# Sparse attention's threshold search: three steps and sixteen candidates in place of six and eight, and the weights' transposes four scores later

## The chip, the cores and the metric

The kernel runs on one core of a Trainium2 chip, in one launch. The metric is the device time of that core in microseconds (us), the median of three runs. TensorE is written PE (its weight loads PEld), VectorE DVE, ScalarE ACT, GpSimd POOL, SyncE SP.

## What is computed

Two transformer layers over x of shape (4, 1024, 128), each an attention and a mixture of experts. The change lies in layer 1's attention, which adds a dense attention of 16 heads and a sparse one of one head. The sparse one, from the reference (b = 4, s = 1024, so kk = 204):

```python
QK = jnp.einsum('bqr,bkr->bqk', Q, K) / math.sqrt(R)
aw = jax.nn.softmax(QK, axis=-1)
kk = max(1, int(s * 0.2))
topv, topi = jax.lax.top_k(aw, kk)
sparse_attn = jnp.zeros_like(aw).at[bi, si, topi].set(topv)
sparse_attn = sparse_attn / (jnp.sum(sparse_attn, axis=-1, keepdims=True) + 1e-09)
sparse_output = jnp.einsum('bqk,bkd->bqd', sparse_attn, V)
```

Each of the 4 x 1024 rows keeps its 204 largest weights of 1,024.

## The kernel before, in words

The stage is `attend`. It goes over 4 batches x 4 groups = 16 groups. A group holds 4 heads of the dense attention and 2 tiles (t = 0, 1) of 128 rows of the sparse attention. Batch 0 is written out, batches 1 to 3 are a loop, and an `end` finishes the last group's sparse work.

**PE's order.** A group has 32 steps n. In step n PE makes one scores tile (`score`, L2414, two matmuls of 512 columns into one of two PSUM buffers), which ACT turns into `probs` (L2388); score n waits for the exponential of n - 2. Two of every four steps also carry four products of probabilities and values (`values`, L2431). Sparse work is hung on fixed steps by the tables `PE_AT`, `ACT_AT` and `DVE_AT`. All of it goes through one PSUM buffer, `misc_ps`, passed on by the semaphore `misc_used`. In PE's order: at n = 0 and 4 the sparse scores of this group's two tiles (`sparse_scores`, L2451); at 8 the transposes of the last group's dense result (`turn_out`, L2458); at 11 and 19 the transposes of the last group's sparse weights (`turn_weights`, L2465); at 15 and 23 their products with the values (`sparse_values`, L2472).

**ACT's order.** At steps 3 and 8 the sum of positive scores (`rows_excess`, L2352), at 12 and 20 the copy of the transposed weights out of PSUM (`keep_turned`, L2365), at 14 and 22 the exponential of the sparse scores (`rows_exp`, L2361).

**DVE's order in a group** (`body`, L2656). Every dependent instruction waits for the one before it (`step.settle()`):

1. `weigh` of the last group's tile 0 (L2594 to L2607): exponentials below the threshold `at` are kept in `junk`, `max` takes the eight largest of them (L2598), the one of rank 204 minus count is the cut (L2601), and weights below the cut become zero (L2607).
2. `keep_scores` of this group's tile 0 (L2525), which frees `misc_ps` for the scores of tile 1.
3. `keep_pv` (L2521): the last group's dense result out of PSUM. It waits for the products of its last key tile, which PE makes at n = 1 and 2 of this group.
4. `weigh` of the last group's tile 1, ending in L2621.
5. `keep_scores` of this group's tile 1. It frees `misc_ps` for `turn_out` at n = 8.
6. `start_search` of tile 0 (L2568 to L2571), `heads_out` of the last group (L2535 to L2550), `start_search` of tile 1.
7. Six `search` steps k = 0 to 5 (L2576 to L2586): count both tiles' elements at or above `at`, and move `at` in proportion to count - AIM. The small instructions compute the step and set it to zero where the count is already in the window. `keep_out` (L2557), which waits for `sparse_values`, stands behind step 1 (tile 0) and step 4 (tile 1); step 5 follows it.

The count has to end between TOP - 7 and TOP - 1 (TOP = 204). `doubts` at the end checks this and ties in all rows; if a row fails, `sparse_again` redoes the whole sparse attention with 26 rounds of `max` and `match_replace` for each tile.

Of the kernel before, what the change touches and what calls it, by code (L numbers as in the profile page):

```python
# [7 lines left out]
ALU = mybir.AluOpType  # L8
# [7 lines left out]
P = 128  # L16
B, T, C = 4, 1024, 128
NT = T // P
TILES = B * NT
# [2116 lines left out]
        a.clear_sems()  # L2136


SEARCH = 7

TRUST = (0.85, 0.8, 0.5, 0.5, 0.35, 0.35)
IN_MIN, IN_MAX = TOP - 7, TOP - 1
AIM = 0.5 * (IN_MIN + IN_MAX)

Z_TOP, DENSITY, MEAN_EXCESS = 0.8416, 0.2800, 0.3989423
# [3 lines left out]

PE_AT = (0, 4, 8, 11, 15, 19, 23)
ACT_AT = (3, 8, 14, 22, 12, 20)
DVE_AT = (1, 4)


def attend(nc, g, f, scratch):
# [10 lines left out]
    with ExitStack() as ctx:  # L2168
# [23 lines left out]
        gain = a.sb("gain", [P, len(TRUST), 2])  # L2192
        count = a.sb("count", [P, 2])
        off = a.sb("off", [P, 2])
        square = a.sb("off_squared", [P, 2])
        near = a.sb("near", [P, 2, 8])
        order = a.sb("order", [P, 8])
        pick = a.sb("pick", [P, 8])
        rank = a.sb("rank", [P, 2])
        cut = a.sb("cut", [P, 2])  # L2200
        nears = a.sb("nears", [P, TILES, 8])
        nearer = a.sb("nearer", [P, TILES, 8])
        ranks = a.sb("ranks", [P, TILES])
        cuts = a.sb("cuts", [P, TILES])
        wrong = a.sb("wrong", [P, TILES])
# [51 lines left out]
        with nc.Block() as block:  # L2257
# [43 lines left out]
            @block.gpsimd  # L2301
            def _(pool):

                def stage_values(b, group):
                    if group >= 2:

                        pool.wait_ge(pv_done, (b * GROUPS + group - 1) * NT)
                    pool.tensor_copy(  # L2308
                        v_pad[:, group % 2, :, :, 0:DH],
                        f.v[:, bass.ds(b * NT, NT), group * 32 : group * 32 + 32].rearrange("p n (h d) -> p n h d", d=DH),  # L2310
                    ).then_inc(v_staged, 1)

                def stage_keys(b):
                    pool.tensor_copy(keys[:], f.sparse_k[:, bass.ds(b, 1), :].rearrange("p b t -> p (b t)")).then_inc(keys_staged, 1)

                stage_keys(0)
                pool.iota(order[:], pattern=[[1, 8]], base=1, channel_multiplier=0, allow_small_or_imprecise_dtypes=True).then_inc(const_ready, 1)
                for k, part in enumerate(TRUST):
                    pool.memset(trust[:, k, :], part / (T * T * DENSITY * MEAN_EXCESS)).then_inc(const_ready, 1)
                pool.wait_ge(const_ready, 1 + len(TRUST))  # L2320
                stage_values(0, 0)
                pool.wait_ge(v_staged, 1)
                f.pads(pool, 1, pads_ready, 0)
                pool.tensor_tensor(gated[:], g.mods[1][:, :, GA * C : GA * C + C], bc(g.row("L1_attn_ln2_b"), B), ALU.mult).then_inc(gated_ready, 1)
                pool.wait_ge(gated_ready, 1)

                def gate(b, last):
                    rows = g.x[:, bass.ds(b * NT, NT), :]
                    pool.tensor_tensor(rows, rows, gated[:, bass.ds(b, 1), :].to_broadcast([P, NT, C]), ALU.add)
                    if not last:  # L2330
                        pool.wait_ge(misc_made, use(b, LAST, 1))
                        stage_keys(b + 1)
                    pool.wait_ge(pv_done, (b + 1) * GROUPS * NT)

                for group in range(1, GROUPS):
                    stage_values(0, group)
                gate(0, False)
                with pool.Fori(1, B - 1) as b:
                    for group in range(GROUPS):
                        stage_values(b, group)  # L2340
                    gate(b, False)
                for group in range(GROUPS):
                    stage_values(B - 1, group)
                gate(B - 1, True)
# [172 lines left out]
            def _(dve):  # L2517
# [55 lines left out]

                def search(step, k):

                    step(dve.tensor_scalar(off[:], count[:], -AIM, None, ALU.add))  # L2576
                    step.settle()
                    step(dve.tensor_tensor(square[:], off[:], off[:], ALU.mult))
                    step(dve.tensor_tensor(off[:], off[:], gain[:, k, :], ALU.mult))
                    step.settle()  # L2580
                    step(dve.scalar_tensor_tensor(out=off[:], in0=square[:], scalar=(AIM - IN_MIN + 0.5) ** 2, in1=off[:], op0=ALU.is_gt, op1=ALU.mult))
                    step.settle()
                    step(dve.tensor_tensor(at[:], at[:], off[:], ALU.add))
                    step.settle()
                    for t in range(2):
                        step(dve.tensor_scalar(junk[:], s[:, t, :], at[:, t : t + 1], None, ALU.is_ge, ALU.add, accum_out=count[:, t : t + 1]))  # L2586
                        step.settle()

                def weigh(step, b, group, t):

                    one = slice(t, t + 1)
                    half = group % 2
                    if t == 0:
                        step(dve.tensor_scalar(rank[:], count[:], -1.0, float(TOP), ALU.mult, ALU.add))  # L2594
                    dve.wait_ge(sparse_exp, (b * GROUPS + group) * 2 + t + 1)
                    step(dve.scalar_tensor_tensor(out=junk[:], in0=s[:, t, :], scalar=at[:, one], in1=e[:, t, :], op0=ALU.is_lt, op1=ALU.mult))
                    step.settle()
                    step(dve.max(near[:, t, :], junk[:]))  # L2598
                    step.settle()
                    step(  # L2600
                        dve.scalar_tensor_tensor(  # L2601
                            out=pick[:], in0=order[:], scalar=rank[:, one], in1=near[:, t, :], op0=ALU.is_equal, op1=ALU.mult, accum_out=cut[:, one]
                        )
                    )
                    step.settle()
                    step(
                        dve.scalar_tensor_tensor(  # L2607
                            out=e[:, t, :], in0=e[:, t, :], scalar=cut[:, one], in1=e[:, t, :], op0=ALU.is_ge, op1=ALU.mult, accum_out=w_sum[:, half, one]
                        )
                    )  # L2610
                    if t == 1:

                        tiles = bass.ds(b * NT + 2 * group, 2)
                        step(dve.tensor_copy(nears[:, tiles, :], near[:]))
                        step(dve.tensor_copy(ranks[:, tiles], rank[:]))
                        step(dve.tensor_copy(cuts[:, tiles], cut[:]))
                        step.settle()

                        step(dve.scalar_tensor_tensor(out=w_sum[:, half, :], in0=z[:], scalar=1e-9, in1=w_sum[:, half, :], op0=ALU.mult, op1=ALU.add))
                        step.settle()  # L2620
                        dve.reciprocal(w_sum[:, half, :], w_sum[:, half, :]).then_inc(w_ready, 1)  # L2621
                        dve.wait_ge(w_ready, b * GROUPS + group + 1)
                    else:
                        step.settle()

                def doubts(step):

                    step(dve.tensor_scalar(wrong[:], ranks[:], float(TOP - IN_MAX), None, ALU.is_lt))
                    step(dve.tensor_scalar(tied[:], ranks[:], 1.0, None, ALU.add))
                    step.settle()  # L2630
                    step(dve.scalar_tensor_tensor(out=wrong[:], in0=ranks[:], scalar=float(TOP - IN_MIN), in1=wrong[:], op0=ALU.is_gt, op1=ALU.max))
                    step(dve.tensor_tensor(nearer[:], bc(order[:], TILES), tied[:].unsqueeze(2).to_broadcast([P, TILES, 8]), ALU.is_equal))
                    step.settle()
                    step(dve.tensor_tensor(nearer[:], nearer[:], nears[:], ALU.mult))
                    step.settle()
                    step(dve.reduce_max(tied[:], nearer[:], AX.X))
                    step.settle()
                    step(dve.tensor_tensor(tied[:], tied[:], cuts[:], ALU.is_equal))
                    step.settle()
                    step(dve.scalar_tensor_tensor(out=tied[:], in0=cuts[:], scalar=0.0, in1=tied[:], op0=ALU.is_gt, op1=ALU.mult))  # L2640
                    step.settle()
                    step(dve.tensor_tensor(wrong[:], wrong[:], tied[:], ALU.max))
                    step.settle()
                    step(dve.reduce_max(f.doubt[:, 1:2], wrong[:], AX.X))
                    step.settle()
# [1104 lines left out]
```

## Time and profile before

| | |
|---|---|
| median of three runs | 1662.32 us (1657.58 to 1662.44) |
| the profiled execution, its own time | 1658.31 us |
| its span | 1656.2 us |
| PE, DVE, ACT, POOL busy, of the span | 77%, 64%, 57%, 25% |
| `probs` exponentials, L2388 | 512, 504.5 us |
| `search` counts, L2586 | 192, 245.6 us |
| first and last start of L2388 | 580.4 and 1279.2 us |

The last row gives where `attend` lies: about 580 to 1305 us of the span. A timeline row is: start, length, engine, line, operation, tiles, how many were merged, and in brackets how long the engine had been idle and what ended that.

### The profile page before, as it was taken

Reading aid. Unit: us, or ns where it says so; the run is one execution under the profiler, and the core shown is the slowest. Engines: PE = TensorE matmul, PEld = TensorE weight load, DVE = VectorE, ACT = ScalarE, POOL = GpSimd, SP = SyncE. Lnnn points to the kernel's source line nnn. Section 1 sums busy time; section 2 is a strip of 40 time slices with the busy share of each in tenths; the row PEclk is TensorE's granted clock in tenths of the full one; section 3 lists DMA queues with packets and bytes.
Section 4 is the critical chain, followed back from the end, with each engine's and each line's share of the span. In section 5 each row is a group of like instructions: output and inputs, shape, how many; then the busy total and the mean of one; then the engine's idle time right before and its main releaser. Section 6 shows DMA issues by size and latency. Waiting matters only on the chain. (4 is left out here: it accounts for less than half of the span.)

```text
span 1656.2 us, 26717 instructions
## 1 busy us (share of the span) xinstructions
PE 1268.5 (77%) x8120; PEld 793.3 (48%) x8121; DVE 1051.9 (64%) x2933; ACT 950.6 (57%) x1407; POOL 420.0 (25%) x462
## 2 busy tenths in 40 slices
PE   6997448687687589899989898989988596664651
PEld 4876348587684323333333333333333474563651
DVE  5563425456367678888898789888888386530212
ACT  4663313232246388888888787888888185432320
POOL 5255670624329220000000000000000003445333
PEclk9998679798789789999999999999999698776875
DMA  9700112221225622222222222221210131112222
GB/s 263 188 4 23 40 57 65 58 74 51 62 61 188 197 33 36 36 37 31 37 36 37 36 36 36 37 38 24 32 24 4 55 103 42 42 35 73 71 55 67
DMA packets 114780, 100.39 MB, mean 61 GB/s; under 512 B 10882, under 2 KB 99424, under 8 KB 114656
## 3 DMA queue, kind: packets, MB, share of 16 engines
q1 hardware_dynamic: 101256, 78.64, 20.1%
q0 software_dynamic: 8192, 16.79, 3.3%
q10 hardware_dynamic: 5208, 3.43, 0.8%
q8 instruction: 63, 1.03, 0.3%
q14 instruction: 61, 0.50, 0.1%
HBM read 54.51 MB, written 44.30 MB: 60 GB/s over the span
## 5 line engine op out<-in xcount | busy, mean ns | idle before, releaser
L2388 ACT ACTIVATE probs<-scores_ps 128x1024 f32<-128x1024 f32 x512 | 504.5, 1027 | 100.8 <-PE scores_ps L2414 97.0
L2414 PE MATMUL scores_ps<-q_pack,k_pack 64*128 64x512 f32 x1024 | 242.4, 498 | 57.6 <-ACT probs L2388 37.2
L2431 PE MATMUL pv_ps<-probs,v_pad 128*32 128x512 f32 x2048 | 284.7, 630 | 1.1 <-ACT probs L2388 1.1
L2414 PEld LDWEIGHTS scores_ps<-q_pack,k_pack 64*128 64x128 f32 x1024 | 97.5, 188 | 347.2 <-ACT probs L2388 267.3
L2586 DVE TENSOR_SCALAR_CACHE_REDUCE junk<-sparse_scores,at 128x1024 f32<-128x1024 f32 x192 | 245.6, 1279 | 6.9
L1401 PE MATMUL up_ps_experts<-x_t_experts,up_weights_now_experts 128*128 128x128 f32 x752 | 115.1, 302 | 74.8 <-DVE up_weights_now_experts L1308 54.6
L1379 ACT ACTIVATE hidden_experts<-pre_experts 128x512 f32<-128x512 f32 x94 | 59.3, 631 | 185.6 <-remote 80.3
L1401 PEld LDWEIGHTS up_ps_experts<-x_t_experts,up_weights_now_experts 128*128 128x128 f32 x752 | 102.5, 212 | 80.7 <-DVE up_weights_now_experts L1308 58.1
L2308 POOL COPY v_pad<-v 128x256 f32<-128x256 f32 (+1 forms) x16 | 6.2, 400 | 457.8 <-PE pv_ps L2431 457.6
L1408 PE MATMUL down_ps_experts<-weights_t,hidden_experts 128*128 x736 | 105.6, 291 | 0.0
L1313 DVE TENSOR_TENSOR pre_experts<-up_ps_experts,weights_t 128x512 f32<-128x512 f32 x94 | 64.6, 687 | 59.6 <-remote 32.5
L3495 ACT ACTIVATE hidden_tail<-up_ps_tail,weights_t 128x160 f32<-128x160 f32 x128 | 41.2, 393 | 103.0 <-remote 68.8
L1408 PEld LDWEIGHTS down_ps_experts<-weights_t,hidden_experts 128*128 128x128 f32 x736 | 98.1, 207 | 0.0
L3329 DVE TENSOR_SCALAR expert_out_t_tail<-down_ps_tail,weights_t,columns_tail 128x160 f32<-128x160 f32 x32 | 14.2, 442 | 128.9 <-remote 79.4
L3182 POOL DMA_INDIRECT expert_rows_dram<-expert_input_tail,send_to_tail x64 | 62.7, 979 | 126.4 <-DVE send_to_tail L3318 108.1
L3194 POOL DMA_INDIRECT picked_tail<-expert_rows_dram,pick_from_tail x64 | 60.5, 946 | 83.6 <-DMA expert_rows_dram<-expert_rows_now_tail 48.0
L1322 DVE TENSOR_TENSOR y_rows_experts<-down_ps_experts,down_bias 128x128 f32<-128x128 f32 x92 | 26.7, 290 | 84.5 <-remote 47.9
L3630 PE MATMUL down_ps_tail<-hidden_tail,down_tail 128*128 128x160 f32 x256 | 53.0, 363 | 34.5 <-issue 19.3
L2431 PEld LDWEIGHTS pv_ps<-probs,v_pad 128*32 128x32 f32 x2048 | 41.1, 109 | 71.0 <-issue 68.5
L3620 PE MATMUL up_ps_tail<-x_t_tail,up_tail 128*128 128x160 f32 x256 | 51.5, 348 | 25.4 <-ACT hidden_tail L3495 21.2
L2472 PE MATMUL misc_ps<-sparse_v,sparse_w_t 128*128 (+1 forms) x512 | 67.4, 286 | 2.2 <-ACT sparse_w_t L2365 2.2
L153 POOL DMA_INDIRECT expert_rows_dram<-expert_input,pick x64 | 62.3, 974 | 19.8 <-issue 18.4
(396 smaller groups left out, 2354.2 us busy)
## 6 DMA issues: line engine op xcount, KB each, us to landing
q_pack<-q_pieces_dram SPq DMA_DIRECT2D x120, 64.0 KB
k_pack<-k_pieces_dram SPq DMA_DIRECT2D x120, 64.0 KB
expert_rows_dram<-zeros SPq DMA_DIRECT2D x1, 6400.0 KB, 21.8
x_rows_experts<-expert_rows_dram SPq DMA_DIRECT2D x25, 256.0 KB
expert_rows_dram<-y_rows_experts SPq DMA_DIRECT2D x46, 128.0 KB
q_pieces_dram<-q_pieces_prep SPq DMA_DIRECT2D x8, 512.0 KB, 3.6
k_pieces_dram<-k_pieces_prep SPq DMA_DIRECT2D x8, 512.0 KB, 4.4
expert_rows_dram<-zeros SPq DMA_DIRECT2D x1, 2560.0 KB, 17.6
```

What stands on the lines that cost most here:

```text
L153: pool.indirect_dma_start(self.rows, bass.IndirectOffsetOnAxis(ap=g.pick0[:, b, k, n : n + 1], axis=0), self.h[:, b * NT + n, :], None).th ...
L1313: dve.tensor_tensor(pre[:, k % 2], up_ps[k % 2][:], up_bias(e).unsqueeze(2).to_broadcast([P, FC, P]), ALU.add).then_inc(pre_ready, 1)
L1379: act.activation(hidden[:, k % 2], pre[:, k % 2], ACT.Gelu).then_inc(hidden_ready, 1)
L1401: ins = pe.matmul(up_ps[k % 2][:, c, :], up_now[:, k % UNROLL, c, :], x_t[:, k % UNROLL, :], start=True, stop=True)
L1408: ins = pe.matmul(down_ps[k % 2][:, 0:C], hidden[:, k % 2, c, :], down_w(e, c), start=(c == 0), stop=(c == FC - 1))
L2388: act.activation(probs[:, kt % 2, 2 * pair : 2 * pair + 2, c * 512 : c * 512 + 512], scores_ps[n % 2][:].rearrange("p (h t) -> p h t", h=2 ...
L2414: ins = pe.matmul(scores_ps[n % 2][:, head * 512 : head * 512 + 512], k_pack[group % 2][rows, pair, kt * P : kt * P + P].bitcast(F32R), q_ ...
L2431: ins = pe.matmul(pv_ps[32 * j : 32 * j + 32, c, :], v_pad[:, group % 2, kt, j, :], probs[:, kt % 2, j, c * 512 : c * 512 + 512], start=(k ...
L2472: ins = pe.matmul(misc[:, 0:C], w_t[:, n, :], f.sparse_v[:, bass.ds(b * NT + n, 1), :].rearrange("p n c -> p (n c)"), start=(n == 0), stop ...
L2586: step(dve.tensor_scalar(junk[:], s[:, t, :], at[:, t : t + 1], None, ALU.is_ge, ALU.add, accum_out=count[:, t : t + 1]))
L3182: pool.indirect_dma_start(expert_rows.rows, bass.IndirectOffsetOnAxis(ap=send_to[:, b, k, n : n + 1], axis=0), n3[:, b % 3, n, :], None).t ...
L3194: pool.indirect_dma_start(picked[:, b % 3, k, n, :], None, expert_rows.rows[0 : B * SLOTS, :], bass.IndirectOffsetOnAxis(ap=pick_from[:, b ...
```

## The change

The search has three steps (SEARCH = 4) with the first three factors of before. A step no longer squares the distance or compares it: one instruction makes (count - AIM) x gain. The window is TOP - 15 to TOP - 1 and AIM its middle. `weigh` takes sixteen candidates: `max`, `match_replace` (the eight found are overwritten by -1), `max` again. Tables that hold candidates are sixteen wide. `PE_AT` has `turn_weights` at 15 and 23 and `sparse_values` at 19 and 27, each four later; `ACT_AT` has `keep_turned` at 16 and 24, `rows_exp` at 17 and 25. `DVE_AT` is (0, 2): `keep_out` of tile 1 stands behind the last search step.

```diff
-SEARCH = 7
-
-TRUST = (0.85, 0.8, 0.5, 0.5, 0.35, 0.35)
-IN_MIN, IN_MAX = TOP - 7, TOP - 1
+SEARCH = 4
+NEAR = 16
+
+TRUST = (0.85, 0.8, 0.5)
+IN_MIN, IN_MAX = TOP - (NEAR - 1), TOP - 1
...
-PE_AT = (0, 4, 8, 11, 15, 19, 23)
-ACT_AT = (3, 8, 14, 22, 12, 20)
-DVE_AT = (1, 4)
+PE_AT = (0, 4, 8, 15, 19, 23, 27)
+ACT_AT = (3, 8, 17, 25, 16, 24)
+DVE_AT = (0, 2)
...
-                    step(dve.tensor_scalar(off[:], count[:], -AIM, None, ALU.add))
-                    step.settle()
-                    step(dve.tensor_tensor(square[:], off[:], off[:], ALU.mult))
-                    step(dve.tensor_tensor(off[:], off[:], gain[:, k, :], ALU.mult))
-                    step.settle()
-                    step(dve.scalar_tensor_tensor(out=off[:], in0=square[:], scalar=(AIM - IN_MIN + 0.5) ** 2, in1=off[:], op0=ALU.is_gt, op1=ALU.mult))
+                    step(dve.scalar_tensor_tensor(out=off[:], in0=count[:], scalar=-AIM, in1=gain[:, k, :], op0=ALU.add, op1=ALU.mult))
                     step.settle()
                     step(dve.tensor_tensor(at[:], at[:], off[:], ALU.add))
...
-                    step(dve.max(near[:, t, :], junk[:]))
+                    step(dve.max(near[:, t, 0:8], junk[:]))
+                    step.settle()
+                    step(dve.match_replace(junk[:], near[:, t, 0:8], junk[:], -1.0))
+                    step.settle()
+                    step(dve.max(near[:, t, 8:NEAR], junk[:]))
```

DVE, from `keep_out` of tile 1 to the end of `weigh` of tile 0, before:

```order
L2557 SCALAR_TENSOR_TENSOR sparse_out_tile<-misc_ps,w_sum,src_tile 128x128
L2576 TENSOR_SCALAR off<-count 128x2
L2578 TENSOR_TENSOR off_squared<-off 128x2
L2579 TENSOR_TENSOR off<-off,gain 128x2
L2581 SCALAR_TENSOR_TENSOR off<-off_squared,off 128x2
L2583 TENSOR_TENSOR at<-at,off 128x2
L2586 TENSOR_SCALAR junk,count<-sparse_scores,at 128x1024 x2
L2594 TENSOR_SCALAR rank<-count 128x2
L2596 SCALAR_TENSOR_TENSOR junk<-sparse_scores,at,sparse_exp 128x1024
L2598 MAX near<-junk 128x8
L2601 SCALAR_TENSOR_TENSOR pick,cut<-order,rank,near 128x8
L2607 SCALAR_TENSOR_TENSOR sparse_exp,w_sum<-sparse_exp,cut 128x1024
```

The same place now:

```order
L2557 SCALAR_TENSOR_TENSOR sparse_out_tile<-misc_ps,w_sum,src_tile 128x128
L2589 TENSOR_SCALAR rank<-count 128x2
L2591 SCALAR_TENSOR_TENSOR junk<-sparse_scores,at,sparse_exp 128x1024
L2593 MAX near<-junk 128x8
L2595 MATCH_REPLACE junk<-near,junk 128x1024
L2597 MAX near<-junk 128x8
L2600 SCALAR_TENSOR_TENSOR pick,cut<-order,rank,near 128x16
L2606 SCALAR_TENSOR_TENSOR sparse_exp,w_sum<-sparse_exp,cut 128x1024
```

The search step that stood between `keep_out` and `weigh` is gone, and `weigh` has two instructions over 1,024 elements more.

PE, from `turn_out` (L2458) to the first `turn_weights` (L2465), before:

```order
L2458 MATMUL misc_ps<-ident,pv 128x128 x8
L2414 MATMUL scores_ps<-q_pack,k_pack 128x512 x2
L2431 MATMUL pv_ps<-probs,v_pad 32x512 x4
L2414 MATMUL scores_ps<-q_pack,k_pack 128x512 x2
L2431 MATMUL pv_ps<-probs,v_pad 32x512 x4
L2414 MATMUL scores_ps<-q_pack,k_pack 128x512 x2
L2465 MATMUL misc_ps<-ident,sparse_exp 128x128 x8
```

And now:

```order
L2458 MATMUL misc_ps<-ident,pv 128x128 x8
L2414 MATMUL scores_ps<-q_pack,k_pack 128x512 x2
L2431 MATMUL pv_ps<-probs,v_pad 32x512 x4
L2414 MATMUL scores_ps<-q_pack,k_pack 128x512 x2
L2431 MATMUL pv_ps<-probs,v_pad 32x512 x4
L2414 MATMUL scores_ps<-q_pack,k_pack 128x512 x6
L2431 MATMUL pv_ps<-probs,v_pad 32x512 x4
L2414 MATMUL scores_ps<-q_pack,k_pack 128x512 x2
L2431 MATMUL pv_ps<-probs,v_pad 32x512 x4
L2414 MATMUL scores_ps<-q_pack,k_pack 128x512 x2
L2465 MATMUL misc_ps<-ident,sparse_exp 128x128 x8
```

Four scores and two sets of value products now stand ahead of the first transpose of the weights; the same four are missing between the last `sparse_values` and the next group.

## Rows read from the trace of the kernel before

**Rows 1.** Windows view: stretch, length, busy us of each engine, clock, DMA
```profile
800.00:1000.00 200.00, 178.11 (x1164) 72.06 (x1160) 173.00 (x462) 167.82 (x190) 5.13 (x6) 0.97 0.22 35
```
**Rows 2.** Waits in 600 to 1300: us in total, times, longest
```profile
PE misc_ps L2458 <- DVEq L2527: 30.6, 15, 3.2
...
DVE rank L2594 <- issue: 6.4, 2, 3.3
```
**Rows 3.** Timeline of PE: first and last `turn_out` inside the loop of groups
```profile
632.02 1.09 PE L2458 MATMUL misc_ps<-ident,pv 128*128 128x128 f32 x8 [1.53 <-DVEq L2527]
...
1248.73 1.09 PE L2458 MATMUL misc_ps<-ident,pv 128*128 128x128 f32 x8 [1.65 <-DVEq L2527]
```
**Rows 4.** Timeline of PE: one group
```profile
902.25 2.05 PE L2472 MATMUL misc_ps<-sparse_v,sparse_w_t 128*128 x16
...
966.17 0.72 PE L2414 MATMUL scores_ps<-q_pack,k_pack 64*128 64x512 f32 x4
...
970.62 0.72 PE L2414 MATMUL scores_ps<-q_pack,k_pack 64*128 64x512 f32 x4
...
982.62 1.09 PE L2458 MATMUL misc_ps<-ident,pv 128*128 128x128 f32 x8 [1.65 <-DVEq L2527]
...
986.92 1.09 PE L2465 MATMUL misc_ps<-ident,sparse_exp 128*128 128x128 f32 x8
...
1002.67 2.05 PE L2472 MATMUL misc_ps<-sparse_v,sparse_w_t 128*128 x16
...
1012.48 0.72 PE L2414 MATMUL scores_ps<-q_pack,k_pack 64*128 64x512 f32 x4
```
**Rows 5.** Timeline of DVE: a `keep_out`, a search step
```profile
904.54 0.35 DVE L2557 SCALAR_TENSOR_TENSOR sparse_out_tile<-misc_ps,w_sum,src_tile 128x128 f32<-128x128 f32 x1 [0.36 <-PE misc_ps L2472]
905.05 0.17 DVE L2576 TENSOR_SCALAR off<-count 128x2 f32<-128x2 f32 x1 [0.16 <-DVE sparse_out_tile L2557]
...
908.56 0.17 DVE L2576 TENSOR_SCALAR off<-count 128x2 f32<-128x2 f32 x1
...
912.07 0.17 DVE L2576 TENSOR_SCALAR off<-count 128x2 f32<-128x2 f32 x1
```
**Rows 6.** Timeline of DVE: from `weigh` of tile 0 to `keep_scores` of tile 1
```profile
975.21 1.23 DVE L2521 COPY pv<-pv_ps 128x1024 f32<-128x1024 f32 x1 [1.42 <-PE pv_ps L2431]
...
981.27 1.23 DVE L2525 TENSOR_SCALAR_CACHE_REDUCE sparse_scores<-misc_ps 128x1024 f32<-128x1024 f32 x1 [0.15 <-DVE w_sum L2621]
...
1011.01 0.17 DVE L2594 TENSOR_SCALAR rank<-count 128x2 f32<-128x2 f32 x1
...
1012.40 1.23 DVE L2598 MAX8 near<-junk 128x8 f32<-128x1024 f32 x1
1013.67 0.23 DVE L2601 SCALAR_TENSOR_TENSOR pick<-order,rank,near 128x8 f32<-128x8 f32 x1
...
1015.38 1.23 DVE L2525 TENSOR_SCALAR_CACHE_REDUCE sparse_scores<-misc_ps 128x1024 f32<-128x1024 f32 x1 [0.15 <-DVE sparse_exp L2607]
...
1017.07 1.23 DVE L2521 COPY pv<-pv_ps 128x1024 f32<-128x1024 f32 x1
1018.22 2.83 DVE L2596 SCALAR_TENSOR_TENSOR junk<-sparse_scores,at,sparse_exp 128x1024 f32<-128x1024 f32 x1
```
**Rows 7.** Timeline of PE: the `turn_out` of the next group and its `turn_weights`
```profile
1026.03 1.97 PE L2458 MATMUL misc_ps<-ident,pv 128*128 128x128 f32 x8 [3.20 <-DVEq L2527]
...
1033.21 1.09 PE L2465 MATMUL misc_ps<-ident,sparse_exp 128*128 128x128 f32 x8
```
**Rows 8.** Windows view of two us there; the third number from the end is the clock
```profile
1026.00:1028.00 2.00, 1.97 (x10) 1.64 (x10) 1.69 (x5) 1.10 (x2) 0.00 (x0) 0.50 0.54 74
```
**Rows 9.** Timeline of DVE and PE: the last group's rest
```profile
1289.71 1.97 PE L2465 MATMUL misc_ps<-ident,sparse_exp 128*128 128x128 f32 x8 [4.98 <-DVEq L2548]
...
1282.30 1.22 DVE L2521 COPY pv<-pv_ps 128x1024 f32<-128x1024 f32 x1 [0.71 <-PE pv_ps L2431]
...
1303.02 0.42 DVE L2632 TENSOR_TENSOR nearer<-order,tied 128x256 f32<-128x256 f32 x1
```

More of the change, by code:

```diff
@@ L2194, in attend @@
         off = a.sb("off", [P, 2])
[L2195 to L2198, printed above, removed]
+        near = a.sb("near", [P, 2, NEAR])
+        order = a.sb("order", [P, NEAR])
+        pick = a.sb("pick", [P, NEAR])
         rank = a.sb("rank", [P, 2])
         cut = a.sb("cut", [P, 2])
-        nears = a.sb("nears", [P, TILES, 8])
-        nearer = a.sb("nearer", [P, TILES, 8])
+        nears = a.sb("nears", [P, TILES, NEAR])
+        nearer = a.sb("nearer", [P, TILES, NEAR])
         ranks = a.sb("ranks", [P, TILES])
@@ L2316, in _ @@
                 stage_keys(0)
-                pool.iota(order[:], pattern=[[1, 8]], base=1, channel_multiplier=0, allow_small_or_imprecise_dtypes=True).then_inc(const_ready, 1)
+                pool.iota(order[:], pattern=[[1, NEAR]], base=1, channel_multiplier=0, allow_small_or_imprecise_dtypes=True).then_inc(const_ready, 1)
                 for k, part in enumerate(TRUST):
@@ L2631, in doubts @@
                     step(dve.scalar_tensor_tensor(out=wrong[:], in0=ranks[:], scalar=float(TOP - IN_MIN), in1=wrong[:], op0=ALU.is_gt, op1=ALU.max))
-                    step(dve.tensor_tensor(nearer[:], bc(order[:], TILES), tied[:].unsqueeze(2).to_broadcast([P, TILES, 8]), ALU.is_equal))
+                    step(dve.tensor_tensor(nearer[:], bc(order[:], TILES), tied[:].unsqueeze(2).to_broadcast([P, TILES, NEAR]), ALU.is_equal))
                     step.settle()
```

## The prediction

> **What bounds the kernel now.** I first read the windows view, to see how full each engine is in the stage that the change touches. In 200 us of it PE is busy 178 us, DVE 173 and ACT 168, at a granted clock of 0.97 [rows 1]. No engine is so full that its work alone sets the pace, so the second view is that of the waits. The long ones between PE and ACT belong to their two score buffers and are not touched. The one that is: PE waits 30.6 us in total, 15 times, ahead of `turn_out`, for DVE to free `misc_ps` by `keep_scores` of tile 1 [rows 2]. The third view is the timeline of one group, for the chain behind that wait. The group from 970.62 to 1012.48 took **41.86 us** [rows 4], 1.65 of them this wait; PE's own way round is therefore 40.21 us.
>
> DVE looks like a second pacemaker: it is busy 86% of the stretch [rows 1], and in one of two neighbouring groups it waits 1.42 us ahead of `keep_pv`, in the other not at all [rows 6]. So both rings, PE's and DVE's, are within some two us of each other, and what matters is in which order the pieces of DVE's work stand to PE's.
>
> **What is removed.** A search step is 3.51 us of DVE (908.56 to 912.07) [rows 5]. Three of six go, 10.5 us a group, and about half a us in each that is left, for its three small instructions less.
>
> **What is added.** `weigh` gets a second `max` and a `match_replace`, for each tile. `max` takes 1.27 us from its start to the next instruction's (1012.40 to 1013.67) [rows 6]. The trace has no `match_replace`. Its nearest row is that `max`, which reads the same 1,024 elements: not under 1.27, and two passes, 2.54, if it goes over the row twice. I take 1.37, a tenth more than `max` because it also writes the row back. Together **2.64 us for each `weigh`**, 5.3 a group; the ends are 2.54 and 3.81. The Trainium skill (VectorE: DVE Perf Modes, section on two Vector instructions with no wait between them) counts it as two instructions, a load of the values and the replacement; by a small DVE instruction of 0.17 us that would be 2.71 in place of 2.64.
>
> DVE's work thus falls by some 6.7 us a group. That is the number which suggests a gain. The rest of the sum is about where the work stands.
>
> **What is moved.** The product of tile 1's weights with the values goes from n = 23 to 27, and `keep_out` of tile 1 from ahead of the last search step to behind it, directly ahead of `weigh`. `keep_out` waits for that product. So everything that follows it on DVE, both `weigh`, both `keep_scores` and `keep_pv`, now starts only when PE has come to n = 27, and PE's `turn_out` waits for the last of it. That closes a ring, which I add up from rows.
>
> - PE, from `turn_out` to the end of tile 1's product: 982.62 to 1002.67 + 2.05 = 22.10 us [rows 4]. Four scores with two sets of products come in between, at 966.17 to 970.62 = 4.45 us [rows 4]. Sum 26.55. On ACT, `keep_turned` and `rows_exp` keep the same distance to PE's pieces within a score; I cost that at nothing, since PE's next two scores are covered by the 2.05 us of the product.
> - DVE, from that end to the next instruction behind `keep_out`: the product of 902.25 + 2.05 = 904.30 [rows 4] was followed at 904.54, and the next one came 0.51 later [rows 5]. Sum 0.75.
> - `weigh` of tile 0: 1011.01 to 1015.38 = 4.37, and 2.64. `keep_scores` to `keep_pv`: 1.69. `keep_pv` to the second `keep_scores`: 6.06, and 2.64 [rows 6]. From there to `turn_out`: 981.27 [rows 6] to 982.62 [rows 4] = 1.35. Sum 18.75.
>
> The ring is 26.55 + 0.75 + 18.75 = **46.05 us**, against 41.86: **+4.19 us a group**. It is the longer one: from the end of the product `keep_pv` can start on DVE after 0.75 + 4.37 + 2.64 + 1.69 = 9.45 us, while PE has its values ready after about 7.9: from the product's end at 1004.72 to the next group's start at 1012.48 it took 7.76 [rows 4], now 4.45 less, 3.31, and from a group's start at 970.62 [rows 4] to `keep_pv` at 975.21 [rows 6] 4.59. The same ring before had 4.45 us less on PE and one search step more, 46.05 - 4.45 - 5.28 + 3.51 = 39.83, and so was hidden behind the 41.86. This check is why I trust it. The search itself has slack now: two steps fit easily between the products at n = 19 and 27.
>
> Between the first and the last `turn_out` there are 14 such gaps (632.02 to 1248.73) [rows 3]: 14 x 4.19 = **+58.7**.
>
> **The clock.** Behind a wait of 3.20 us the granted clock is 0.50, the lower of its levels, 1.2 GHz [rows 8], and from `turn_out` to `turn_weights` it takes 1033.21 - 1026.03 = 7.18 us [rows 7] in place of 986.92 - 982.62 = 4.30 behind a wait of 1.65 [rows 4]: 2.88 lost. Now PE idles 46.05 - 40.21 = 5.8 us a group, a little of it at n = 4 and some 5 ahead of `turn_out`, so I expect the lower clock behind each. How often was it there before? The 14 gaps are 616.7 us, 14 x 41.86 is 586.0, and 30.7 is left. POOL accounts for 4 x 1.55 (an instruction of 2.83 us that otherwise takes 1.28, once a batch, beside POOL's sum over x) [rows 6], the two turns of the loop for about 3.3 each [rows 2], and the clock for what is left, at most 17.9. I take 2.4 a gap for the new kernel, under 2.88 since part of the slow time falls into the wait: 33.6, so **+16** (bounds 0 and 22). The Trainium skill (TensorE: Matmul & The Clock Gate, section on HAM oscillation) says that such repeated waits put every following burst at half clock and cost half the throttled time; by it the 6.7 us up to 1032.8 would cost 3.4 a gap, +30 in all. The row's 2.88 decides.
>
> **The ends.** The first `turn_out` comes 2.6 later, with a us of clock: +3.6. In the last group `keep_pv`, at 1282.30 [rows 9], was 33.57 behind the last `turn_out`, and will be 26.55 + 0.75 + 4.37 + 2.64 = 34.3: +0.7. The second `weigh` lies bare there, PE waiting 4.98 us for what follows it [rows 9]: +2.6. `doubts` has three instructions of 0.42 us over 256 elements [rows 9] that now have 512: +0.8. A us of clock: in all +5. The slowed instruction beside POOL comes some 2.6 us later against POOL's, which does not move, and may miss it: -5 (bounds 0 and -6.2).
>
> **Sum.** 58.7 + 16 + 3.6 + 5 - 5 = +78 on the profiled 1658.3 us. Its time is 4.0 below the median of the runs; adding 78 to the one and to the other gives 1736 and 1740, and I say 1737.
>
> **Rivals.**
> - *DVE's load decides* (faster). If the stage were paced by how much DVE has to do, 6.7 us a group would go; PE's own way round lets at most the wait of 1.65 and the clock behind it go, 14 x 1.65 and some 16, 39: 1621. For it speaks 86% and the group without a wait at `keep_pv`. Against it: `keep_out` in front of `weigh` and n = 27. The ring falls to 41.86 only if both additions together cost 5.28 - 4.19 = 1.09, that is under 0.55 us for each `weigh`; the second `max` alone is 1.27. 4%.
> - *The clock stays as it is*: the ring holds, no +16: 1721. The two waits of 1.65 and 3.20 bear out the opposite. 13%.
> - *`match_replace` takes two passes*: 1.17 more, 28 times, 33: 1770. Nothing in the trace bears on it. 10%.
> - *The search no longer converges* and `sparse_again` runs: 32 tiles x 26 rounds of some 2.6 us, about +2160: 3820. Following the code's arithmetic on the reference's own sparse scores, the counts after three steps lie between 192 and 201 in a window of 189 to 203, so 2%.
> - *Nothing measurable*, several small terms of mine being wrong together: 3%.
> - My forecast: 68%.
>
> **Range and chances.** Low: each ring half a us shorter (7 less), no clock term (16 less), nothing at the ends (9 less): 1705. High: `match_replace` in two passes, 1770, and a us more: 1771. About 0.3% is what a measurement of this kernel can tell from no change. Faster 0.04, same 0.03, slower 0.93.
>
> **What would show it.** Right: the `turn_out` starts some 48 us apart in place of 44; waits of about 5 us ahead of L2458, and clock 0.5 behind most of them; DVE less busy in sum, waiting ahead of `keep_out` of both tiles and no longer ahead of `keep_pv`; `match_replace` near 1.3 us. Wrong: DVE waiting at `keep_pv`, gaps of 42 us, or a stage after `attend` that runs at all.

## The result, and the profile after

The changed kernel takes 1724.97 us, median of 10 runs (1718.6 to 1729.54), against 1658.25 us for the kernel before in 10 runs of its own (1651.68 to 1662.64): ratio **1.0401**, 95% interval 1.038 to 1.0422. It is slower, by 67 us; the forecast was 1737. The profiled execution took 1720.99 us with a span of 1719.3, 63.1 more than the span before.

The first view is that of the windows: stretch, length, busy us of PE, PEld, DVE, ACT and POOL, clock, DMA. The first line is the stretch of [rows 1], the second runs from the first to the last `turn_out`.

```profile
800.00:1000.00 200.00, 166.85 (x1062) 67.36 (x1060) 133.37 (x289) 154.09 (x174) 4.50 (x6) 0.92 0.19 32
627.86:1302.82 674.96, 562.40 (x3585) 229.00 (x3585) 447.15 (x980) 521.61 (x589) 16.24 (x20) 0.92 0.18 30
```

DVE has 133 us of work in 200 where it had 173 [rows 1], so the change did take the load off it. The stretch between the two `turn_out` nevertheless grew from 616.71 us [rows 3] to 674.96. All three engines are less full than before; what got longer is a chain that goes round among them.

The waits from 600 to 1360, us in total, times, longest:

```profile
DVE sparse_out_tile L2557 <- PE misc_ps L2472: 165.8, 25, 9.5
...
PE misc_ps L2458 <- DVEq L2527: 81.2, 15, 5.9
...
DVE rank L2589 <- issue: 6.6, 2, 3.3
```

PE's wait ahead of `turn_out` was 30.6 us over 15 [rows 2]; it is 81.2 over 15 now. DVE in turn waits for PE's products ahead of `keep_out`. Neither is full and each waits for the other once or twice a group: that is what a ring looks like in a table of waits. (A ring here is a chain of work that starts at one engine's release of a buffer, goes round over the engines and comes back to the same release a group later. The longest ring sets the length of a group.) The timeline of PE has one turn of it (start, us, engine, line):

```profile
627.86 1.83 PE L2458 MATMUL misc_ps<-ident,pv 128*128 128x128 f32 x8 [4.12 <-DVEq L2527]
...
1012.85 1.97 PE L2458 MATMUL misc_ps<-ident,pv 128*128 128x128 f32 x8 [5.32 <-DVEq L2527]
...
1039.39 0.82 PE L2472 MATMUL misc_ps<-sparse_v,sparse_w_t 128*128 x5
1039.83 1.61 PE L2472 MATMUL misc_ps<-sparse_v,sparse_w_t 128*128 x13
...
1060.88 1.97 PE L2458 MATMUL misc_ps<-ident,pv 128*128 128x128 f32 x8 [5.78 <-DVEq L2527]
...
1302.82 1.97 PE L2458 MATMUL misc_ps<-ident,pv 128*128 128x128 f32 x8 [5.33 <-DVEq L2527]
```

and the timeline of DVE its other half:

```profile
1041.48 0.35 DVE L2557 SCALAR_TENSOR_TENSOR sparse_out_tile<-misc_ps,w_sum,src_tile 128x128 f32<-128x128 f32 x1 [4.03 <-PE misc_ps L2472]
1041.99 0.17 DVE L2589 TENSOR_SCALAR rank<-count 128x2 f32<-128x2 f32 x1 [0.15 <-DVE sparse_out_tile L2557]
...
1043.38 1.23 DVE L2593 MAX8 near<-junk 128x8 f32<-128x1024 f32 x1
1044.64 0.09 DVE L2595 MATCH_VALUE_LOAD junk<-near,junk 128x8 f32 x1
1044.72 1.21 DVE L2595 MATCH_REPLACE8 junk<-near,junk 128x1024 f32<-128x1024 f32 x1
1045.96 1.23 DVE L2597 MAX8 near<-junk 128x8 f32<-128x1024 f32 x1
1047.22 0.23 DVE L2600 SCALAR_TENSOR_TENSOR pick<-order,rank,near 128x16 f32<-128x16 f32 x1
...
1048.95 1.23 DVE L2525 TENSOR_SCALAR_CACHE_REDUCE sparse_scores<-misc_ps 128x1024 f32<-128x1024 f32 x1 [0.15 <-DVE sparse_exp L2606]
...
1050.46 1.23 DVE L2521 COPY pv<-pv_ps 128x1024 f32<-128x1024 f32 x1
1051.60 1.70 DVE L2591 SCALAR_TENSOR_TENSOR junk<-sparse_scores,at,sparse_exp 128x1024 f32<-128x1024 f32 x1
...
1059.54 1.23 DVE L2525 TENSOR_SCALAR_CACHE_REDUCE sparse_scores<-misc_ps 128x1024 f32<-128x1024 f32 x1 [0.15 <-DVE w_sum L2620]
```

Round once: `turn_out` at 1012.85 to the end of tile 1's product, taken as 1039.39 + 2.05 = 1041.44, is 28.59 us on PE. From there to `rank` at 1041.99 is 0.55, and from `rank` to the next `turn_out` at 1060.88 is 18.89. The sum is 48.03, and `keep_pv` at 1050.46 has no wait in front of it any more, where it had up to 1.42 us [rows 6].

The clock behind the wait, by the windows view (the third number from the end):

```profile
1012.00:1014.00 2.00, 1.15 (x6) 1.15 (x7) 1.82 (x6) 1.15 (x2) 0.00 (x0) 0.50 0.51 65
1014.00:1016.00 2.00, 2.00 (x10) 0.91 (x12) 1.56 (x8) 0.41 (x1) 0.00 (x0) 0.50 0.02 5
1016.00:1018.00 2.00, 2.00 (x14) 0.34 (x10) 1.68 (x10) 0.78 (x2) 0.00 (x0) 0.71 0.01 4
1018.00:1020.00 2.00, 1.44 (x12) 0.37 (x4) 1.89 (x5) 1.60 (x2) 0.00 (x0) 1.00 0.00 0
```

PE's part is 26.55 us by the rows at full clock; taking that as given, 28.59 - 26.55 = 2.04 us is what the lower level costs in this turn. The low level lasts here from 1012.85 to about 1017.2, and half of these 4.3 us is 2.15, so the two agree within 0.1. It began before, inside the wait:

```profile
1007.53:1012.85 5.32, 0.00 (x0) 0.00 (x1) 4.88 (x13) 1.67 (x3) 0.00 (x0) 0.76 0.56 84
```

A mean of 0.76 over the 5.32 us of the wait is some 2.6 us at 0.50. PE does nothing there, so that part costs nothing.

### The profile page after: what moved, and what is told of

It reads as the page before. It is cut to its first block and busy times, and to the rows that moved or that the text cites. A ratio compares the mean times of both kernels' runs of the same rounds, so it can differ in the third digit from the quotient of the medians.

```text
span 1719.3 us, 26230 instructions
## 1 busy us (share of the span) xinstructions
PE 1277.9 (74%) x8120; PEld 802.9 (47%) x8121; DVE 948.3 (55%) x2453; ACT 950.9 (55%) x1407; POOL 419.3 (24%) x459
## 5 line engine op out<-in xcount | busy, mean ns | idle before, releaser
L2557 DVE SCALAR_TENSOR_TENSOR sparse_out_tile<-misc_ps,w_sum,src_tile 128x128 f32<-128x128 f32 x32 | 11.2, 351 | 212.5 <-PE misc_ps L2472 171.8
L2581 DVE TENSOR_SCALAR_CACHE_REDUCE junk<-sparse_scores,at 128x1024 f32<-128x1024 f32 x96 | 122.8, 1279 | 3.4
L2458 PE MATMUL misc_ps<-ident,pv 128*128 128x128 f32 x128 | 30.4, 417 | 83.4 <-DVEq L2527 81.2
```

## The experiments

Two accounts had to be told apart first. **The ring**: the price is `weigh` standing twice in a chain that PE waits for, and the removed steps stand where nobody waits. **The load**: what DVE has to do in sum sets the pace. All ratios are against the kernel before, in runs on the same chip.

**Sixteen candidates alone.** The kernel before with all six steps and all old places, and the edit below (with the window TOP - 15 to TOP - 1 and the tables sixteen wide, as in the change):

```diff
+NEAR = 16
-                    step(dve.max(near[:, t, :], junk[:]))
+                    step(dve.max(near[:, t, 0:8], junk[:]))
+                    step.settle()
+                    step(dve.match_replace(junk[:], near[:, t, 0:8], junk[:], -1.0))
+                    step.settle()
+                    step(dve.max(near[:, t, 8:NEAR], junk[:]))
```

> The kernel before with one part of the change: sixteen candidates (max, match_replace, max), with six steps and all places as before. Ring theory (the group is as long as the longest way round between PE and DVE): the way from PE's last value products over keep_pv, the second weigh and keep_scores to turn_out grows by one weigh's 2.58 us, from 41.86 to 44.4 us, DVE's own way over keep_out to about 44.8, and the clock falls behind each turn_out for some 2 us: turn_out to turn_out 46.8 in place of 44.05, so +38 over 14 gaps and +5 at the end, about 1701 us. Load theory (DVE's amount of work sets the pace): 5.2 us for each of 15 groups, 1736 us. If only the new place of keep_out costs something: 1658 us.

Measured: 1724.4 us, ratio 1.0412 [1.0387, 1.0436]. That is as slow as the whole change, and between what the ring (1701) and the load (1736) had given; neither forecast held. The windows view of 600 us:

```profile
640.00:1240.00 600.00, 506.80 (x3206) 205.64 (x3205) 534.87 (x1315) 465.17 (x526) 13.50 (x18) 0.93 0.20 31
```

DVE is busy 535 us of 600. Its timeline, both `keep_out` of one group and the start of `weigh`:

```profile
980.06 0.35 DVE L2558 SCALAR_TENSOR_TENSOR sparse_out_tile<-misc_ps,w_sum,src_tile 128x128 f32<-128x128 f32 x1 [1.06 <-PE misc_ps L2473]
...
991.29 0.35 DVE L2558 SCALAR_TENSOR_TENSOR sparse_out_tile<-misc_ps,w_sum,src_tile 128x128 f32<-128x128 f32 x1 [0.24 <-DVE junk L2587]
...
995.30 0.17 DVE L2595 TENSOR_SCALAR rank<-count 128x2 f32<-128x2 f32 x1
```

In this group of 47.52 us (966.25 to 1013.77 between its `turn_out`) DVE waits for PE 1.06 us here and 0.36 ahead of `pv_inv`; the second `keep_out` waits for DVE's own last instruction, and the last search step and `weigh` follow at once. So DVE's own round, about 46 us, is a third ring, longer than the two that I had priced, and the group is this round and the 1.42 us in which DVE waits for PE. I had left it out: 41.86 less the 0 to 1.42 us that DVE waited [rows 6], and 5.16 more, is 45.6 to 47.0, which was there to be added up. It doesn't bind in the changed kernel, where DVE stands still for 4.03 us ahead of one `keep_out` and for some 9 us ahead of the other.

**Three steps alone.** The kernel before with eight candidates, its old places, and:

```diff
-SEARCH = 7
-TRUST = (0.85, 0.8, 0.5, 0.5, 0.35, 0.35)
+SEARCH = 4
+TRUST = (0.85, 0.8, 0.5)
-DVE_AT = (1, 4)
+DVE_AT = (0, 2)
```

`doubts` is left out, here and in the next experiments with three steps and eight candidates in one tile or both. That is worth little: from the last `keep_out` to the next instruction behind `doubts` it is 3.7 us in the trace of before, 4.5 in the changed kernel with its wider tables, and 2.4 without `doubts`.

> The kernel before with the other part alone: three search steps in place of six, eight candidates, all of PE's and ACT's places as before, keep_out behind steps 0 and 2. The check of doubt at the end is left out (so a few rows whose count is not yet in the window keep a wrong cut). DVE loses 10.5 us a group. Ring theory: the way from the last value products over keep_pv, weigh and keep_scores to turn_out holds no search step, so the gap stays 41.86 at full clock: 1658 us, within 4, and DVE just idles. Load theory: the wait of 1.65 a group and the slow clock behind it go, some 39 us: 1620 us.

Measured: 1653.63 us, ratio 0.9983 [0.9963, 1.0004], no difference. Its waits from 640 to 1240:

```profile
DVE sparse_out_tile L2557 <- PE misc_ps L2472: 74.3, 22, 4.3
...
PE misc_ps L2458 <- DVEq L2527: 27.3, 13, 3.2
```

Over 10 us a group less work on DVE bought nothing: it went into waits ahead of `keep_out`, and PE's wait ahead of `turn_out` kept its size. This decides against the load as the pace of the kernel before.

**The old places.** The changed kernel with the tables put back:

```diff
-PE_AT = (0, 4, 8, 15, 19, 23, 27)
-ACT_AT = (3, 8, 17, 25, 16, 24)
+PE_AT = (0, 4, 8, 11, 15, 19, 23)
+ACT_AT = (3, 8, 14, 22, 12, 20)
```

> The changed kernel with PE's and ACT's places as before (weights' transposes at 11 and 19, their products at 15 and 23), three steps and sixteen candidates kept. Ring theory: the ring that closes over keep_out and n = 27 loses 4.45 us and falls under the one over keep_pv, 44.4 us, so 44.4 in place of 45.7 and the same loss of clock: -1.3 x 14, about 1707 us. If the later places are the whole cost: back to 1658 us. If they cost nothing: 1725 us.

Measured: 1715.08 us, ratio 1.0376 [1.0348, 1.0403]. By the medians that is 10 us faster than the changed kernel; by the ratios it is 4, and the intervals overlap (1.0401 [1.038, 1.0422]). Between the first and the last `turn_out` the two profiles differ by 4.0 us (674.96 and 670.94). So the later places cost at most some 10 us of the 67, and the rest is there without them. In my sum they were 4.45 of a ring's 46.05, which reads as if they made the loss. They don't: another ring is nearly as long. The forecast for this experiment, 1707, was 8 too low; the section on the prediction comes back to it.

**The later places alone**, with eight candidates and three steps. This is the kernel before with `SEARCH`, `TRUST` and the three tables of the change; the window and the instructions of a step stay as before, and `doubts` is left out:

> The changed kernel with eight candidates (no match_replace, no second max), the later places and three steps kept; the check of doubt at the end is left out. Ring theory: the ring over keep_out and n = 27 falls by two times 2.58 from 45.7 to 40.5 us and is hidden behind the 41.86 of the one over keep_pv: 1658 us within 5. If the later places cost something by themselves, the time lies above 1680.

Measured: 1651.37 us, ratio 0.9982 [0.9968, 0.9997], the same as with the old places, and 5 us under the 1656.3 of the kernel before in the same comparison. With the short `weigh` the ring over the product is 45.57 - 2 x 2.58 = 40.4 us and lies under 41.86.

**One tile at a time.** The old places, and the two added instructions for tile 0 only, then for tile 1 only:

```diff
+                    if t == 0:
-                    step(dve.match_replace(junk[:], near[:, t, 0:8], junk[:], -1.0))
-                    step.settle()
-                    step(dve.max(near[:, t, 8:NEAR], junk[:]))
-                    step.settle()
+                        step(dve.match_replace(junk[:], near[:, t, 0:8], junk[:], -1.0))
+                        step.settle()
+                        step(dve.max(near[:, t, 8:NEAR], junk[:]))
+                        step.settle()
```

The second kernel has `if t == 1:` in the same place.

> The changed kernel with all places of before (as in the third experiment), and the match_replace and second max in weigh of tile 0 alone; tile 1 keeps eight candidates (so rows of tile 1 with a rank above eight keep a wrong cut, and the check of doubt is left out). Ring theory: the way from PE's last value products to turn_out has no longer weigh in it, and tile 0's weigh lies in front of keep_pv, where DVE waits anyway: 1656 us within 5, turn_out to turn_out 44. A theory by which 2.58 us cost the same wherever DVE does them: half of the 59 us of the third experiment, 1686 us.

> The same with the two instructions in weigh of tile 1 alone (tile 0 keeps eight candidates and the check of doubt is left out). Ring theory: all of the third experiment's cost is here, since tile 1's weigh is the one between keep_pv and turn_out: 2.58 us and about 2.2 us of slow clock in each of 15 groups, 1712 us within 6. The other theory: 1686 us.

Measured: tile 0 alone 1656.61 us, ratio 0.9975 [0.9956, 0.9993]; tile 1 alone **1715.18 us**, ratio 1.033 [1.0307, 1.0353]. The same two instructions, 2.58 us, cost nothing in one place and some 57 us in the other; and with both tiles (the third experiment, 1715.08) it is no slower than with tile 1 alone. The waits of the second kernel, 640 to 1240:

```profile
DVE sparse_out_tile L2557 <- PE misc_ps L2472: 93.5, 20, 6.2
PE misc_ps L2458 <- DVEq L2527: 55.4, 12, 5.8
...
DVE pv L2521 <- PE pv_ps L2431: 18.8, 12, 2.5
```

The last line names the second ring: DVE waits for PE ahead of `keep_pv`, where in the changed kernel it did not. From `turn_out` PE goes on to the last products of the heads, DVE copies them by `keep_pv`, then comes `weigh` of tile 1, then `keep_scores` of tile 1, which frees `misc_ps` for `turn_out`. Before, `keep_pv` to `turn_out` was 982.62 - 975.21 = 7.41 us [rows 4, 6] and the rest of that ring 41.86 - 7.41 = 34.45. Tile 0's `weigh` stands ahead of `keep_pv`, inside a wait. Tile 1's stands behind it, in the ring: 41.86 + 2.58 = 44.4. In the trace of tile 1 alone `keep_pv` to `turn_out` is 10.00 us in most groups, 2.59 more than 7.41. That makes 36 us over the 14 gaps; the other 20 are for the most part the clock, as the next section works out.

**The exchange.** If that is so, tile 1's `weigh` has to leave the stretch between `keep_pv` and `keep_scores`. In the changed kernel, `keep_scores` of tile 1 is put ahead of it. `weigh` still reads the last group's scores of tile 1, so `s` gets a third buffer, and tile 1 alternates between two:

```diff
-        s = a.sb("sparse_scores", [P, 2, T])
+        s = a.sb("sparse_scores", [P, 3, T])
...
-                    dve.tensor_scalar(s[:, t, :], misc[:], 1.0, None, ALU.mult, ALU.max, accum_out=top[:, t : t + 1]).then_inc(scores_kept, 1)
+                    dve.tensor_scalar(s[:, t * (1 + group % 2), :], misc[:], 1.0, None, ALU.mult, ALU.max, accum_out=top[:, t : t + 1]).then_inc(scores_kept, 1)
...
                     if prev:
                         keep_pv(step, *prev)
+                    after_pv()
+                    if prev:
                         weigh(step, *prev, 1)
...
-                        finish(step, prev, lambda: keep_scores(step, b, group, 0))
-                        keep_scores(step, b, group, 1)
+                        finish(step, prev, lambda: keep_scores(step, b, group, 0), lambda: keep_scores(step, b, group, 1))
```

> The changed kernel with keep_scores of tile 1 ahead of weigh of tile 1 instead of behind it; tile 1's scores get two buffers for that (4 KB a partition more). Ring theory: the way from keep_pv to turn_out loses weigh's 7.5 us, the ring over n = 27 falls to 38 us and what is left is PE's own 40.2 us, the wait at turn_out and the slow clock behind it go: 14 x 7.9 less than the changed kernel, about 1615 us, under both kernels. If DVE's amount of work set the pace, the same as the changed kernel, 1725 us.

Measured: **1618.18 us** (1612.54 to 1621.9), ratio 0.974 [0.9706, 0.9773]: 40 us faster than the kernel before, and it does all of the changed kernel's work. Its windows view:

```profile
630.00:1200.00 570.00, 534.38 (x3559) 214.03 (x3556) 440.14 (x975) 511.39 (x586) 16.20 (x20) 1.00 0.23 36
```

Two `turn_out` in its PE timeline:

```profile
997.56 1.10 PE L2458 MATMUL misc_ps<-ident,pv 128*128 128x128 f32 x8
...
1037.97 1.09 PE L2458 MATMUL misc_ps<-ident,pv 128*128 128x128 f32 x8
```

And the exchanged pieces in its DVE timeline:

```profile
1033.35 1.23 DVE L2521 COPY pv<-pv_ps 128x1024 f32<-128x1024 f32 x1
1034.49 1.22 DVE L2525 TENSOR_SCALAR_CACHE_REDUCE sparse_scores<-misc_ps 128x1024 f32<-128x1024 f32 x1
...
1035.94 1.27 DVE L2591 SCALAR_TENSOR_TENSOR junk<-sparse_scores,at,sparse_exp 128x1024 f32<-128x1024 f32 x1
```

`keep_scores` of tile 1 follows `keep_pv` by 1.14 us where it took 9.08; no bracket stands behind `turn_out`, the gap is 40.41 us, PE is busy 94% of the time, and the clock is 1.00. PE's own way round, with its short waits for ACT's exponentials in it, is the bound now; I had put it at 40.21. (ACT is busy 90% of the time, so the two are close together.)

**The exchange in the kernel before**, to see how much of that is the exchange itself:

> The kernel before with the same exchange of keep_scores and weigh of tile 1 (six steps, eight candidates, places as before). The wait at turn_out goes, but weigh, start_search and heads_out now stand between keep_pv and the first turn_weights at n = 11: 30.1 us of PE's and 11.6 of DVE's, 41.7 us in place of 41.86, and DVE's own work is some 41 us: no gain, 1650 us within 8. If the wait at turn_out alone were the cost: 1620 us.

Measured: 1629.23 us, ratio 0.9818 [0.9796, 0.9841]. I was 21 us too high, and the rival's 1620 was nearer. Two `turn_out` and the windows view:

```profile
832.54 1.09 PE L2458 MATMUL misc_ps<-ident,pv 128*128 128x128 f32 x8
874.11 1.09 PE L2458 MATMUL misc_ps<-ident,pv 128*128 128x128 f32 x8
```

```profile
630.00:1200.00 570.00, 518.53 (x3472) 211.14 (x3472) 513.40 (x1362) 498.14 (x569) 16.25 (x20) 0.99 0.22 35
```

The plain gap is as I had worked out (874.11 - 832.54 = 41.57), but I had kept the clock's loss and POOL's. Both are gone: the first and the last `turn_out` of the loop are 589.04 us apart (626.28 to 1215.32), and 14 x 41.57 with the loop's 6.6 is already 588.6; no L2596 takes longer than 1.28 us. Its waits from 640 to 1240 have, beside the short ones for ACT, only this one on PE of any size:

```profile
PE misc_ps L2465 <- DVEq L2548: 18.4, 14, 1.8
```

None is longer than 1.8 us; the clock from 630 to 1200 is 0.99, against 0.96 in the kernel before.

**The exchange with the old places** (the changed tables put back, as above):

> The seventh experiment's kernel (keep_scores of tile 1 ahead of weigh, three steps, sixteen candidates) with PE's and ACT's places as before: the weights' transposes at 11 and 19 in place of 15 and 23. Ring theory: weigh, start_search and heads_out, some 14.2 us of DVE with the sixteen candidates, now stand between keep_pv and the transposes at n = 11, and PE takes 30.1 us from there to the next keep_pv: 44.3 us in place of 40.4, and the wait is long enough for the slow clock, 2 us more: about 14 x 6 = 80 us above the seventh, 1698 us. If the later places are worth nothing by themselves, as the third and fourth experiments alone would suggest: 1618 us, as the seventh.

Measured: 1688.64 us, ratio 1.0175 [1.0147, 1.0203]: 9 us under the forecast and 70 above the rival's 1618. Where the 9 us lie was not followed up. Its waits from 640 to 1240:

```profile
PE misc_ps L2465 <- DVEq L2548: 51.2, 13, 4.3
```

One of them in its PE timeline:

```profile
905.57 1.45 PE L2465 MATMUL misc_ps<-ident,sparse_exp 128*128 128x128 f32 x8 [3.83 <-DVEq L2548]
```

The wait is now ahead of `turn_weights` at n = 11, for `heads_out`, which stands behind both `weigh` on DVE. With `turn_weights` at n = 15 it is 2.2 us in sum from 640 to 1200. So the two halves need each other: the later places cost 4 to 10 us without the exchange and give 70 (1688.64 to 1618.18) with it.

## Why the prediction was right, and where its sizes were off

Direction, mechanism and range held. By the steps of the sum:

- **What is added.** Taken 2.64 a `weigh`; it is 2.58 (1044.64 to 1047.22), the loading of eight values 0.09, the replacement 1.21, `max` 1.23. One pass, so the rival with two passes is out.
- **The ring over the product.** Taken 26.55 + 0.75 + 18.75 = 46.05. It is 26.55 + 0.55 + 18.47 = **45.57** (18.89 less 0.42 for the instruction slowed beside POOL). PE's part fits but is not tested by itself, since the clock's 2.04 was found with it. 0.20 is missing between the product's modelled end and `keep_out` (0.04 here, 0.24 by [rows 4, 5]), 0.12 in the additions and 0.18 between `keep_scores` and `keep_pv` (1.51 for 1.69). 14 x 3.71 = 51.9 in place of 58.7.
- **The clock.** Taken 2.4 a gap; 2.04 in the turn above. Over all: 14 x 45.57 = 638.0, the two turns of the loop 6.6, POOL 2.9 (next item), and the trace has 674.96, so 27.5 are left for the clock, 1.96 a gap. It went from at most 17.9 to 27.5, **+9.6** for a forecast of +16. The rule of the Trainium skill (TensorE: Matmul & The Clock Gate, section on HAM oscillation) is that the loss is half of the throttled time. This turn agrees if only the time behind the wait is counted (4.3 us, half is 2.15, against 2.04); with the 2.6 us inside the wait the rule would give 3.5. What made +30 of it was the 6.7 us behind a wait that I had put in from one place of the kernel before. "The row's 2.88 decides" was nearer but also that one place.
- **POOL.** The instruction of 2.83 us [rows 6] (2.70 to 2.83 in the four batches) now takes 1.61 to 1.73. But it is slowed in seven groups and not in four: besides POOL's sum it also meets POOL's copy of the keys in three of them. That is 2.9 us in place of at most 6.2: -3.3, taken -5.
- **The ends.** The wait ahead of the first `turn_out` grew from 1.53 to 4.12 as forecast, but from the stage's first exponential to that `turn_out` it took 50.49 us after 51.63 before, 1.1 less and not 3.6 more: the clock in that stretch was 0.97, before 0.89. Besides, the stage started 3.0 us earlier, with nothing changed ahead of it. From the last `turn_out` to the last `keep_out` it was 59.22 in place of 53.37, +5.9, and three instructions of `doubts` took 0.69 each in place of 0.42 [rows 9], +0.8: +6.7 for a forecast of +5.

Together 51.9 + 9.6 - 3.3 = 58.2 between the `turn_out`, -1.1 and -3.0 in front, +6.7 behind, and some 2 in the stages after: 63.1. Against +78, the step that failed most is the size of the clock's term (6 us too high) and of the small terms behind the product (7 too high), and then the first group.

**What the prediction did not see.** It held the ring over `keep_pv` to be harmless (`keep_pv` can start after 9.45 us, "while PE has its values ready after about 7.9"). That comparison is right and says only which of the two is longer. It does not say that the other is 44.4, so that of the 3.71 us a group 2.58 are there without any of the moved places. The sentence "The rest of the sum is about where the work stands" blamed n = 27 and `keep_out` for what was to 70% (2.58 of 3.71) the second `weigh`. Only the experiments with one tile at a time and the old places put this right. The forecast stands, since the ring that it adds up is the longest of the changed kernel, and `keep_pv` has no wait in it. But with the old places the same sum gives 46.05 - 4.45 = 41.60, under 41.86 and so no loss, and that kernel was 59 us slower.

For the kernel with the old places 14 x 44.44 = 622.2, loop 6.6 and POOL 5.9 make 635; its `turn_out` were 670.94 apart, so 36 are left for the clock, more than in the changed kernel. The clock column of the windows view bears this out. Asked gap by gap, 2 x (1 - clock) x length gives the time at the low level: 45 us over the 14 gaps before, 101 in the changed kernel, 97 with the old places. Inside PE's waits ahead of `turn_out`, where it costs nothing, lie 1.5, 38 and 17 of these. Half of the rest is 22, 32 and 40, near the 18, 27.5 and 36 that the sums leave. With the old places PE's wait is shorter (4.24 in many groups, against 5.3 to 5.9), so less of the low time falls into it and more onto PE's work. Of one such wait:

```profile
1007.41:1011.65 4.24, 0.00 (x1) 0.00 (x1) 3.83 (x12) 1.65 (x3) 0.00 (x0) 0.90 0.59 88
```

0.90 over 4.24 us is 0.8 us at the low level, where the changed kernel had 2.6. This is also why the forecast of that experiment, with "the same loss of clock", was 8 too low, and why 2.58 us of work cost 57.

*DVE's load decides* was out for the changed kernel and for three steps alone; only with six steps and sixteen candidates does DVE's own round come within 1.5 us of the group. The shorter search earns nothing by itself. That it is what lets sixteen candidates fit beside PE's 40 us is argued from DVE's 46 us in the first experiment; the exchange with six steps and sixteen candidates was not run.

## What to carry to other kernels

When no engine is full and two of them wait for each other, add up every ring that passes through the wait, not the longest alone: an edit costs what it adds to the rings that are within a few us of the pace, and nothing elsewhere (2.58 us in tile 0's `weigh`: 0; in tile 1's: 57 us in the run). Look first at what stands between an engine's release of a shared buffer and the event that allows it; one more buffer and two calls exchanged were worth more than the 10.5 us of work a group that the search lost. Each ring needs its price at the slow clock too: there an edit can cost more than its own length. A change that loses may still be half of one that wins, so try it again when the wait it ran into has been moved.

## What the runs showed of the hardware

- PE's waits cost more than their length, through the clock. With PE's wait ahead of `turn_out` at 5.3 us the clock is 0.50 behind it and 2.04 us more are lost; in the changed kernel with the exchange, where PE waits 2.2 us in sum ahead of `turn_weights` (640 to 1200), the clock is 1.00; in the kernel before with the exchange, with waits of up to 1.8 us, it is 0.99. I had not expected the clock's share to go to nothing so completely in that kernel; it is most of the 21 us that I missed there.
- The length of the wait alone doesn't say what follows. In the kernel before, a wait of 1.65 us at 982.62 has 15 us at clock 1.00 behind it, and one of 1.73 at 939.27 has 0.89, some 3.5 us at the low level:

```profile
982.62:998.00 15.38, 15.00 (x105) 6.87 (x106) 13.57 (x45) 13.05 (x16) 0.00 (x0) 1.00 0.19 30
939.27:955.00 15.73, 15.36 (x100) 6.60 (x100) 13.92 (x46) 12.24 (x15) 0.00 (x0) 0.89 0.04 8
```

  What else decides it was not found.
- A DVE instruction over two SBUF inputs and 1,024 columns takes 1.28 us. Beside POOL's sum over x (2.37 us) it takes up to 2.83 before [rows 6] and 1.70 in the changed kernel, and it ends 1.1 us behind POOL's end both times (POOL 1017.57 to 1019.95 and DVE to 1021.05; POOL 1049.85 to 1052.22 and DVE to 1053.30). With the exchange the two no longer meet, and none takes longer than 1.28.
- Replacing eight values in a row of 1,024 fp32 elements in place takes 1.21 us, as long as one `max` over it, and their loading 0.09.
